# First norm and first experts in one block: exponent set by GpSimd, router weights split behind the norm, down weights scaled one step later

## The chip, the cores and the metric

The kernel runs on all 8 cores of one Trainium2 chip, with no communication between them. Each core runs the whole stack of six layers for one batch entry, and the last layers only for its own share of the tokens. The metric is the device time of the slowest core in microseconds (us); lower is better.

## The reference

`x` is (2, 1024, 256) in f32. The residual stack is

```
x = x + 0.5 * L0_ffn(layernorm(x))      # experts: this case
x = x + L0_attn(layernorm(x))           # softmax attention
x = x + 0.5 * L0_ffn(layernorm(x))      # the same experts again
x = x + 0.5 * L1_ffn(layernorm(x))      # ternary weights
x = x + L1_attn(layernorm(x))           # squared attention
x = x + 0.5 * L1_ffn(layernorm(x))
```

The expert layer scores each token with `sqrt(softplus(xt @ gate_w.T))`, takes the two best of 8 experts after adding `gate_b`, and sums over the experts `(cw * silu(xt @ w1.T) * (xt @ w3.T)) @ w2.T`, plus one shared expert without a weight. The inner size is 176 for each expert.

## The kernel before

The 1024 tokens of a core stand on 128 partitions in 8 tiles of 256 features. They are worked on in two chunks of 512 tokens (`NCH` = 2, `TPC` = 4 tiles each).

`moe_layer` is two blocks, one behind the other. A block is a set of instruction streams, one for each engine, and it ends with a barrier of all five engines (the rows of its branch instructions have L178). SyncE's stream of a block is only DMA issues.

- **`first_norm`** (first block). SyncE issues `x` (its half), `neghalf` and `identf`, and then `loads`: `w1`, `w3`, `sel`, `w2` (all shown as `w` or `sel`). ScalarE issues its half of `x`, `gate_w`, and six constants of which `iota` and `gate_b` are the last. VectorE computes the statistics of chunk 0, splits the router's weights into three bf16 parts (`route.split_gate`, L309 to L313), computes the statistics of chunk 1, normalizes both chunks (L219) and takes the low halves of the turned activations (L229). GpSimd computes the inverse root of the variance as a power with the exponent tile `neghalf` (L239), behind a wait for `neghalf` and `identf`. TensorE turns the normalized tiles (L250), ScalarE takes the high halves (L261). VectorE's stream ends with a wait for all six constants, `gate_loaded`.
- **`experts`** (second block). SyncE issues `late`, 26 copies that begin with `w_gate_up` (2 MB), the ternary layer's weights, in one piece. TensorE computes the router's scores (L330) and the norm of the router's weights (L723), then goes through `STEPS` = 26 steps: `up(s)` multiplies both chunks' activations with a slice of `w1` and `w3` (L691), `combine(s - 5)` spreads the routing weights (L701), `down(s - 7)` multiplies with `w2` (L713). VectorE runs the route's chain (L362 to L430), `product(s)` (L785), `low` (L793) and `hidden` (L802). ScalarE runs `silu` (L766), `high` (L748), and scales `w2` slice by slice (L775) with `hs.inverse`, which VectorE writes at L612.

The order in each stream is written out by hand, step by step. `beside` adds the preparation of later layers to the steps: at step `LEAD` = 5 ScalarE casts the first piece of `w_gate_up` (L893, L895, L896), and at step 6 TensorE sums it (L903).

Two waits frame what follows:

```
dve.wait_ge(k.gate_loaded, 16 * k.n_gate)        # last in first_norm's VectorE stream
pe.wait_ge(gate_norm_ready, 1)                   # TensorE, ahead of up(0); VectorE sets it at L819
```

Of the kernel before, what the change touches and what calls it, by code (L numbers as in the profile page):

```python
# [8 lines left out]
P = 128  # L9
# [5 lines left out]
D = 256  # L15
KD = D // P
TT = TOK // P

CH = 512
NCH = TOK // CH  # L20
TPC = CH // P
# [3 lines left out]
JC = -(-(E + 1) * INTER // P)  # L25
LEAD = 5
# [136 lines left out]
def first_norm(k, X, PS, identf, neghalf, XH, XL, loads, route):  # L163

    nc = k.nc
    with ExitStack() as ctx:
        stats = k.stats[:, 0:TT, :]
        w = [k.sb(ctx, f"ln_w{i}", [P, TT], F32) for i in range(7)]
        mean, dif, m2, d2, v1, var, rstd = w
        XN = k.sb(ctx, "ln_xn", [P, 2, TPC, D], F32)  # L170
        stat_done = k.sem("stat_done")
        var_ready = k.sem("var_ready")
        rstd_ready = k.sem("rstd_ready")
        xn_ready = k.sem("xn_ready")
        xt_ready = k.sem("xt_ready")
        hi_ready = k.sem("hi_ready")
        evacuated = k.sem("evacuated")
        with nc.Block() as block:  # L178

            @block.sync  # L180
            def _(sp):
                k.load_sync(sp)
                for dst, src, loaded in loads:
                    sp.dma_start(dst, src).then_inc(loaded, 16)

            @block.vector
            def _(dve):
                def tokens(n):
                    dve.wait_ge(k.x_loaded[n], 32)
                    for t in range(TPC * n, TPC * (n + 1)):  # L190
                        token_stats(dve, stats, X, t, stat_done)

                def variance(n):
                    mean, dif, m2, d2, v1, var, _ = (t[:, TPC * n:TPC * (n + 1)] for t in w)
                    st, before = stats[:, TPC * n:TPC * (n + 1), :], (TPC + 6) * n + TPC
                    dve.wait_ge(stat_done, before)
                    dve.tensor_tensor(mean, st[:, :, 1], st[:, :, 4], ALU.add).then_inc(stat_done, 1)
                    dve.tensor_tensor(dif, st[:, :, 1], st[:, :, 4], ALU.subtract).then_inc(stat_done, 1)
                    dve.tensor_tensor(m2, st[:, :, 2], st[:, :, 5], ALU.add).then_inc(stat_done, 1)
                    dve.wait_ge(stat_done, before + 3)  # L200
                    dve.tensor_scalar(mean, mean, 0.5, None, ALU.mult).then_inc(stat_done, 1)
                    dve.tensor_tensor(d2, dif, dif, ALU.mult).then_inc(stat_done, 1)
                    dve.tensor_scalar(v1, m2, 1.0 / D, LN_EPS, ALU.mult, ALU.add).then_inc(stat_done, 1)
                    dve.wait_ge(stat_done, before + 6)
                    dve.scalar_tensor_tensor(out=var, in0=d2, scalar=0.25, in1=v1, op0=ALU.mult, op1=ALU.add).then_inc(var_ready, 1)

                tokens(0)
                variance(0)
                route.split_gate(dve)
                tokens(1)  # L210
                variance(1)

                def normalize(n):
                    dve.wait_ge(rstd_ready, n + 1)
                    if n >= 2:
                        dve.wait_ge(xt_ready, KD * (n - 1))
                    for j in range(TPC):
                        t = TPC * n + j
                        dve.tensor_scalar(XN[:, n % 2, j, :], X[:, t, :], mean[:, t:t + 1], rstd[:, t:t + 1],  # L219
                                          ALU.subtract, ALU.mult).then_inc(xn_ready, 1)  # L220

                normalize(0)
                for n in range(NCH):
                    if n + 1 < NCH:
                        normalize(n + 1)
                    chunk = slice(n * CH, (n + 1) * CH)
                    for d in range(KD):
                        dve.wait_ge(hi_ready, KD * n + d + 1)
                        dve.tensor_tensor(XL[:, d, chunk], PS[:, KD * (n % 2) + d, 0:CH], XH[:, d, chunk],  # L229
                                          ALU.subtract).then_inc(evacuated, 1)  # L230
                dve.wait_ge(k.gate_loaded, 16 * k.n_gate)

            @block.gpsimd
            def _(pool):
                pool.wait_ge(k.norm_loaded, 16 * k.n_norm)
                for n in range(NCH):
                    half = slice(TPC * n, TPC * (n + 1))
                    pool.wait_ge(var_ready, n + 1)
                    pool.tensor_tensor(rstd[:, half], var[:, half], neghalf[:, 0:TPC], ALU.pow).then_inc(rstd_ready, 1)  # L239

            @block.tensor
            def _(pe):
                pe.wait_ge(k.norm_loaded, 16 * k.n_norm)
                for n in range(NCH):
                    pe.wait_ge(xn_ready, TPC * (n + 1))
                    if n >= 2:
                        pe.wait_ge(evacuated, KD * (n - 1))
                    for d in range(KD):
                        for j in range(TPC):
                            mm = pe.transpose(PS[:, KD * (n % 2) + d, j * P:(j + 1) * P],  # L250
                                              XN[:, n % 2, j, d * P:(d + 1) * P], identf[:, :])
                        mm.then_inc(xt_ready, 1)

            @block.scalar
            def _(act):
                k.load_scalar(act)
                for n in range(NCH):
                    chunk = slice(n * CH, (n + 1) * CH)
                    for d in range(KD):
                        act.wait_ge(xt_ready, KD * n + d + 1)  # L260
                        act.activation(XH[:, d, chunk], PS[:, KD * (n % 2) + d, 0:CH],  # L261
                                       ACT.Copy).then_inc(hi_ready, 1)


class Route:
# [59 lines left out]
    def scores(self, pe, XH, XL, n=None):  # L325
        sel, _, _ = self.part(n)
        for t in range(sel.start, sel.stop):
            for s, src in enumerate((XH, XL)):
                for d in range(KD):
                    mm = pe.matmul(self.G2[:, t * PARTS * E:(t + 1) * PARTS * E], src[:, d, t * P:(t + 1) * P],  # L330
                                   self.gate[:, d, :, :], start=(s == 0 and d == 0), stop=(s == 1 and d == 1))
        mm.then_inc(self.scores_ready, 1)
# [282 lines left out]
def experts(k, X, PS, XH, XL, W, C, stat_done, beside, route, CWT, squared=None, late=()):  # L615
# [11 lines left out]
    with ExitStack() as ctx:  # L627
# [36 lines left out]
        with nc.Block() as block:  # L664

            if late:
                @block.sync
                def _(sp):
                    for dst, src, loaded in late:
                        sp.dma_start(dst, src).then_inc(loaded, 16)  # L670

            @block.gpsimd
            def _(pool):
                if squared is not None:
                    hs.root(pool, C["neghalf"])
                for s in range(STEPS + LEAD):
                    beside.run("pool", s, pool)

            @block.tensor
            def _(pe):  # L680
# [37 lines left out]
                if squared is not None:  # L718
                    pe.wait_ge(route.gate_ready, 1)
                route.scores(pe, XH, XL)  # L720
# [22 lines left out]
            def _(act):  # L743
# [10 lines left out]
                if squared is not None:  # L754
                    act.wait_ge(k.experts_loaded, 32)
                    square(0)
                for s in range(STEPS + LEAD):
# [11 lines left out]
                    if LEAD <= s < LEAD + JC and squared is not None:  # L769
                        c = s - LEAD  # L770
                        w2 = W["w2"][:, c, :]
                        if c == 0:
                            act.wait_ge(k.down_loaded, 32)
                            act.wait_ge(hs.ready, 1)
                        act.activation(w2, w2, ACT.Copy, scale=hs.inverse[:, c:c + 1]).then_inc(w2_ready, 1)  # L775
# [4 lines left out]
            def _(dve):  # L780
# [2203 lines left out]
def moe_layer(k, X, PS, C, W, XH, XL, norm, beside, loads, late):  # L2984

    with ExitStack() as ctx:
# [4 lines left out]
        first_norm(k, X, PS, C["identf"], C["neghalf"], XH, XL, loads, route)  # L2991
        experts(k, X, PS, XH, XL, W, C, norm.stat_done, beside, route, CWT, (W2, squares_ready), late)
# [255 lines left out]
```

## Time and profile before

| | |
|---|---|
| median of 3 runs | 575.88 us (575.67 to 576.11) |
| the profiled execution's own time | 578.17 us |
| its span, core 6, the slowest | 576.4 us |
| spans of the 8 cores | 570.2 to 576.4 us |
| TensorE busy in the span | 509.2 us (88%) |
| VectorE, ScalarE, GpSimd busy | 428.3, 356.8, 185.7 us |

The span runs from the first to the last instruction of a core; the own time is that of the whole execution and is 1.8 us longer. Times in the views count from the span's start. A row of the timeline is start, duration, engine, line, operation, output and inputs, and, where the engine stood idle before it, in brackets how long and what ended that. Engines whose name ends in q are the queues that issue: SPq and ACTq for DMAs.

### The profile page before, as it was taken

Reading aid. Unit: us, or ns where it says so; the run is one execution under the profiler, and the core shown is the slowest. Engines: PE = TensorE matmul, PEld = TensorE weight load, DVE = VectorE, ACT = ScalarE, POOL = GpSimd, SP = SyncE. Lnnn points to the kernel's source line nnn. Section 1 sums busy time; section 2 is a strip of 40 time slices with the busy share of each in tenths; the row PEclk is TensorE's granted clock in tenths of the full one; section 3 lists DMA queues with packets and bytes.
Section 4 is the critical chain, followed back from the end, with each engine's and each line's share of the span. In section 5 each row is a group of like instructions: output and inputs, shape, how many; then the busy total and the mean of one; then the engine's idle time right before and its main releaser. Section 6 shows DMA issues by size and latency. Waiting matters only on the chain. (4 is left out here: it accounts for less than half of the span.)

```text
span 576.4 us, 10280 instructions; the slowest of 8 cores (570.2 to 576.4 us)
## 1 busy us (share of the span) xinstructions
PE 509.2 (88%) x3814; PEld 250.1 (43%) x3814; DVE 428.3 (74%) x921; ACT 356.8 (62%) x528; POOL 185.7 (32%) x224
## 2 busy tenths in 40 slices
PE   0789999878899899999999998999987997999965
PEld 0435655441312223323323354654564554846544
DVE  4677888666898799999997637879876675664244
ACT  0657774431647587887887885673454866766724
POOL 1010102210037676776564520016602544200004
PEclk9999999995759799999999999999999999999979
DMA  7690000023310000000000000000004300000000
GB/s 215 204 289 5 1 1 1 1 52 90 94 48 1 1 1 2 1 1 2 2 2 3 1 1 1 1 1 1 1 1 103 135 1 0 1 1 2 3 0 18
DMA packets 16288, 18.63 MB, mean 32 GB/s; under 512 B 7992, under 2 KB 13784, under 8 KB 15984
## 3 DMA queue, kind: packets, MB, share of 16 engines
q1 hardware_dynamic: 14688, 17.26, 10.0%
q10 hardware_dynamic: 1552, 0.73, 0.5%
q8 instruction: 30, 0.49, 0.4%
q14 instruction: 18, 0.15, 0.1%
HBM read 16.34 MB, written 1.57 MB: 31 GB/s over the span
## 5 line engine op out<-in xcount | busy, mean ns | idle before, releaser
L1749 DVE TENSOR_REDUCE maxima<-banks 128x1 f32<-128x512 f32 x256 | 159.2, 680 | 17.5 <-PE banks L1585 16.5
L1721 ACT ACTIVATE pt<-banks 128x1024 f32<-128x1024 f32 x128 | 129.0, 1025 | 40.9 <-PE banks L1607 37.0
L1585 PE MATMUL banks<-k_stack,q_stack 48*128 48x512 f16 x256 | 89.8, 428 | 3.9 <-DVE maxima L1749 3.0
L1622 PE MATMUL banks<-pt,v_aug 128*32 128x256 f32 x1024 | 82.1, 402 | 0.0
L1607 PE MATMUL banks<-q_stack,k_stack 58*128 58x512 f16 x256 | 71.6, 403 | 0.0
L1585 PEld LDWEIGHTS banks<-k_stack,q_stack 48*128 48x128 f16 x256 | 21.0, 95 | 72.0 <-DVE maxima L1749 48.8
L1798 POOL TENSOR_TENSOR pt<-pt,own 128x512 f32<-128x512 f32 x32 | 40.7, 1279 | 23.6 <-ACT pt L1721 23.6
L691 PE MATMUL banks<-x_high,w 128*128 128x512 f16 x104 | 40.4, 389 | 1.0 <-DVE moe_s L785 0.8
L2064 PE MATMUL banks<-x_high,w 128*128 128x512 f16 x104 | 39.5, 379 | 1.2 <-DVE w_gate_up L2156 1.2
L691 PE MATMUL banks<-x_low,w 128*128 128x512 f16 x104 | 40.3, 387 | 0.0
L2064 PE MATMUL banks<-x_low,w 128*128 128x512 f16 x104 | 39.4, 379 | 0.0
L1622 PEld LDWEIGHTS banks<-pt,v_aug 128*32 128x32 f32 x1024 | 21.7, 110 | 40.6 <-issue 29.6
L995 PE MATMUL banks<-x_high,wq_ternary 128*128 128x512 f16 (+1 forms) x88 | 30.6, 357 | 2.6 <-DVE ff_h L1107 1.6
L1068 POOL TENSOR_TENSOR ff_ss<-ff_ss,ff_sq 128x512 f32<-128x512 f32 (+1 forms) x21 | 24.6, 1171 | 24.2 <-ACT ff_sq L1040 24.1
L995 PE MATMUL banks<-x_low,wq_ternary 128*128 128x512 f16 (+1 forms) x88 | 30.5, 357 | 0.0
L2124 ACT ACTIVATE w_gate_up<-banks 128x512 f32<-128x512 f32 x26 | 15.5, 595 | 24.0 <-PE banks L2064 23.8
L2084 PE MATMUL banks<-w,q_scale 128*128 128x256 bf16 x208 | 27.1, 273 | 3.7 <-DVE q_scale L2160 2.2
L1107 DVE SCALAR_TENSOR_TENSOR ff_h<-banks,ffn_scale,ff_s 128x512 f32<-128x512 f32 (+1 forms) x22 | 14.4, 653 | 20.1 <-PE banks L995 13.4
L713 PE MATMUL banks<-w,moe_h_halves 128*128 128x256 bf16 x208 | 27.1, 273 | 1.9 <-DVE moe_h_halves L793 1.5
L785 DVE TENSOR_TENSOR moe_s<-banks,moe_s 128x512 f32<-128x512 f32 x26 | 17.9, 687 | 12.0 <-ACT moe_s L766 11.4
L2156 DVE TENSOR_TENSOR w_gate_up<-banks,w_gate_up 128x512 f32<-128x512 f32 x26 | 17.9, 687 | 11.3 <-ACT w_gate_up L2124 7.8
L1018 PE MATMUL banks<-wq_ternary,ff_h_halves 128*128 128x256 bf16 x160 | 21.6, 273 | 4.4 <-DVE ff_h_halves L1077 2.8
(402 smaller groups left out, 1004.0 us busy)
## 6 DMA issues: line engine op xcount, KB each, us to landing
w<-in_w SPq DMA_DIRECT2D x3, 832.0 KB, 13.5
w_gate_up<-in_w_gate_up SPq DMA_DIRECT2D x1, 2048.0 KB, 10.3
v_aug<-in_zeros SPq DMA_DIRECT2D x4, 512.0 KB, 6.3
q_stack<-qk_parts SPq DMA_DIRECT2D x18, 64.0 KB, 2.2
w_proj<-in_w_proj SPq DMA_DIRECT2D x1, 1024.0 KB, 9.6
q_stack<-in_zeros SPq DMA_DIRECT2D x2, 512.0 KB, 7.6
k_stack<-qk_parts SPq DMA_DIRECT2D x12, 48.0 KB, 2.0
x<-in_x ACTq DMA_DIRECT2D x2, 256.0 KB, 6.1
```

The costliest lines, as they stand in the source:

```text
L691: mm = pe.matmul(PS[:, bank, :], w[:, d, cols], src[:, d, n * CH:(n + 1) * CH], start=(d == 0 and q == 0), stop=(d == 1 and q == 1))
L713: mm = pe.matmul(Y[:, j, :], HP[:, b, part, j * P:(j + 1) * P], W["w2"][:, c, :], start=(c == 0 and part == 0 and j % 2 == 0), stop=(c == ...
L995: mm = pe.matmul(PS[:, bank, 0:CH], GU[:, d, cols_at(off + c * P, P)], src[:, d, n * CH:(n + 1) * CH], start=(d == 0 and q == 0), stop=(d ...
L1068: pool.tensor_tensor(SS[:, n % 2, :], SS[:, n % 2, :], SQ[:, b, :], ALU.add).then_inc(ss_ready, 1)
L1585: pe.matmul(PS[:, bank["max", a], :], QS[rows, pair, half * CH + i * P:half * CH + (i + 1) * P], KS[rows, pair // 2, kh * CH:(kh + 1) * CH ...
L1607: pe.matmul(PS[:, 2 * j + e, :], KS[rows, unit, s * P:(s + 1) * P], QS[rows, 2 * unit + j, half * CH:(half + 1) * CH], start=True, stop=Tr ...
L1622: mm = pe.matmul(PO[32 * g:32 * g + 32, cols], VA[:, ev % NKV, key_tile(r), :], PT[:, r % PT_BUF, g, cols], start=(st == 0 and piece == 0) ...
L1721: act.activation(PT[:, r % PT_BUF, 2 * j:2 * j + 2, :], PS[:, 2 * j:2 * j + 2, :], ACT.Exp).then_inc(exp_done, 1)
L1749: dve.tensor_reduce(M[:, p, e * TPC + i:e * TPC + i + 1, kh], PS[:, bank["max", a], :], X_AX, ALU.max).then_inc(max_done, 1)
L1798: pool.tensor_tensor(tile, tile, L["own"][:, :].unsqueeze(1).broadcast_to([P, GRP, P]), ALU.mult).then_inc(own_masked, 1)
L2064: mm = pe.matmul(PS[:, bank, :], w[:, d, cols], src[:, d, n * CH:(n + 1) * CH], start=(d == 0 and q == 0), stop=(d == 1 and q == 1))
L2084: mm = pe.matmul(Y[:, j, :], HP[:, b, part, j * P:(j + 1) * P], W["w2"][:, c, :], start=(c == 0 and part == 0 and j % 2 == 0), stop=(c == ...
```

## The change

`first_norm` no longer opens a block. It returns its five streams, and `experts` runs each at the head of its own stream, so that one block is left. With it go four moves:

- GpSimd sets a small tile to -0.5 and uses it as the exponent; its wait for `neghalf` and `identf` comes behind both powers.
- VectorE splits the router's weights behind `normalize(1)` and ahead of the low halves, and no longer between the statistics of the two chunks.
- TensorE's scores wait for the low halves chunk by chunk (`ready=head.added`) and for the split weights.
- ScalarE scales slice `c` of `w2` at step `LEAD + 1 + c` and no longer at `LEAD + c`.

The wait for `gate_loaded` stays where it was in VectorE's order. The core of the diff (the rest is the same text at another indentation):

```diff
-                tokens(0)
-                variance(0)
-                route.split_gate(dve)
-                tokens(1)
-                variance(1)
+        tokens(0)
+        variance(0)
+        tokens(1)
+        variance(1)
...
+            if n + 1 < NCH:
+                normalize(n + 1)
+                route.split_gate(dve)
...
+        dve.wait_ge(k.gate_loaded, 16 * k.n_gate)
+    def gpsimd(pool):
+        pool.memset(exponent[:, :], -0.5).then_inc(exponent_set, 1)
+        pool.wait_ge(exponent_set, 1)
...
+            pool.tensor_tensor(rstd[:, half], var[:, half], exponent[:, :], ALU.pow).then_inc(rstd_ready, 1)
+        pool.wait_ge(k.norm_loaded, 16 * k.n_norm)
...
+    return Engines(tensor, scalar, vector, gpsimd, sync, evacuated)
...
             @block.sync
             def _(sp):
+                head.sync(sp)
                 for dst, src, loaded in late:
                     sp.dma_start(dst, src).then_inc(loaded, 16)
...
+                head.tensor(pe)
+                pe.wait_ge(route.gate_ready, 1)
+                route.scores(pe, XH, XL, ready=head.added)
...
+                head.scalar(act)
+                act.wait_ge(k.experts_loaded, 32)
+                square(0)
...
-                    if LEAD <= s < LEAD + JC and squared is not None:
-                        c = s - LEAD
+                    if LEAD < s <= LEAD + JC and squared is not None:
+                        c = s - LEAD - 1
...
+                head.vector(dve)
```

In `Route.scores` the added lines are:

```diff
+            if ready is not None and t % TPC == 0:
+                pe.wait_ge(ready, KD * (t // TPC + 1))
```

**SyncE's stream, at the seam of the two blocks.** Names are the destinations of the copies. Before:

```order
L184 DMA w_124<-in_w 128x3328
L184 DMA w_125<-in_w 128x3328
L184 DMA sel<-in_sel 128x1664
L184 DMA w_127<-in_w 128x3328
L178 UNCONDITIONAL_BRANCH
L667 UNCONDITIONAL_BRANCH [waits barrier_Pool_Activation_PE_DVE_SP_release]
L670 DMA w_gate_up<-in_w_gate_up 128x4096
L670 DMA wq<-in_wq 128x512
```

And now:

```order
L182 DMA w_124<-in_w 128x3328
L182 DMA w_125<-in_w 128x3328
L182 DMA sel<-in_sel 128x1664
L182 DMA w_127<-in_w 128x3328
L670 DMA w_gate_up<-in_w_gate_up 128x4096
L670 DMA wq<-in_wq 128x512
```

Nothing stands between the issue of `w2` and that of `w_gate_up` any more.

**VectorE's stream, at the same seam** (`gate_squares` is the first step of the norm of the router's weights, `rt_sc` the first of the route's chain). Before:

```order
L229 TENSOR_TENSOR x_low<-banks,x_high 128x512 [waits hi_ready_241] x4
L178 UNCONDITIONAL_BRANCH [waits gate_constants_loaded_176]
L779 UNCONDITIONAL_BRANCH [waits barrier_Pool_Activation_PE_DVE_SP_release]
L818 TENSOR_TENSOR gate_squares<-gate_w 128x16
L819 TENSOR_REDUCE gate_norm<-gate_squares 128x1 [waits route_step_216]
L362 TENSOR_REDUCE rt_sc<-banks 128x64 [waits gate_scores_ready_215]
```

And now:

```order
L226 TENSOR_TENSOR x_low<-banks,x_high 128x512 [waits hi_ready_243] x4
L820 TENSOR_TENSOR gate_squares<-gate_w 128x16 [waits gate_constants_loaded_176]
L821 TENSOR_REDUCE gate_norm<-gate_squares 128x1 [waits route_step_216]
L362 TENSOR_REDUCE rt_sc<-banks 128x64 [waits gate_scores_ready_215]
```

The barrier has gone, and the wait for the six constants stands ahead of `gate_squares` itself.

**ScalarE's stream, at step 5** (`moe_s` is `silu`, `w_127` a slice of `w2`, `wq_ternary` the cast of the first piece of `w_gate_up`). Before:

```order
L766 ACTIVATE moe_s<-banks 128x512 [waits gate_ready_249] x4
L775 ACTIVATE w_127<-w_127,moe_inverse 128x256 [waits moe_scale_ready_33,down_weights_loaded_178]
L893 ACTIVATE wq_ternary<-w_gate_up 128x512 [waits w_ffn_loaded0_179]
L895 ACTIVATE w_gate_up<-wq_ternary 128x512 [waits q_cast_185]
L896 ACTIVATE w_gate_up<-wq_ternary 128x512
L766 ACTIVATE moe_s<-banks 128x512 [waits gate_ready_249]
L748 ACTIVATE moe_h_halves<-moe_h 128x512 [waits h_ready_254]
```

And now:

```order
L767 ACTIVATE moe_s<-banks 128x512 [waits gate_ready_251] x4
L895 ACTIVATE wq_ternary<-w_gate_up 128x512 [waits w_ffn_loaded0_179]
L897 ACTIVATE w_gate_up<-wq_ternary 128x512 [waits q_cast_185]
L898 ACTIVATE w_gate_up<-wq_ternary 128x512
L767 ACTIVATE moe_s<-banks 128x512 [waits gate_ready_251]
L749 ACTIVATE moe_h_halves<-moe_h 128x512 [waits h_ready_256]
L776 ACTIVATE w_127<-w_127,moe_inverse 128x256 [waits moe_scale_ready_33,down_weights_loaded_178]
```

The scaling, with its wait for `hs.ready` (`moe_scale_ready`), now stands behind three passes of the ternary cast, a `silu` and a `high`.

## Rows read from the trace of the kernel before

**Rows 1.** Cores, the slowest: span and mean granted TensorE clock
```profile
core 6: 576.4 us, clock 0.951
```

**Rows 2.** Busy time by stretch, 70 to 80 us: PE, PEld, DVE, ACT, POOL
```profile
70.00:80.00 10.00, 10.00 (x61) 5.71 (x60) 8.64 (x14) 8.16 (x17) 0.00 (x0) 1.00 0.00 0
```

**Rows 3.** Timeline, the seam between the two blocks
```profile
18.51 0.69 DVE L229 TENSOR_TENSOR x_low<-banks,x_high 128x512 f16<-128x512 f32 x1 [0.16 <-ACT x_high L261]
20.98 0.33 SPq L670 DMA_DIRECT2D w_gate_up<-in_w_gate_up  x1
21.00 1.59 ACT L752 ACTIVATE weight_squares<-w 128x1664 bf16<-128x1664 bf16 x1 [2.52 <-PEq L178]
21.02 0.17 DVE L818 TENSOR_TENSOR gate_squares<-gate_w 128x16 f32<-128x16 f32 x1 [1.82 <-PEq L178]
21.88 0.56 PE L723 MATMUL banks<-gate_norm,neghalf 128*128 128x1 f32 x2
22.07 0.36 DVE L362 TENSOR_REDUCE rt_sc<-banks 128x64 f32<-128x192 f32 x1 [0.66 <-PE banks L330]
...
23.11 0.63 PE L691 MATMUL banks<-x_high,w 128*128 128x512 f16 x1
25.98 0.38 PE L691 MATMUL banks<-x_high,w 128*128 128x512 f16 x1
```

**Rows 4.** Timeline, ScalarE's last issue of the first block
```profile
5.30 1.08 ACTq L139 DMA_DIRECT2D gate_b<-in_gate_b  x1
```

**Rows 5.** DMA issues: KB each, median us from issue to landing
```profile
w_gate_up<-in_w_gate_up SPq DMA_DIRECT2D x1, 2048.0 KB, 10.3
gate_b<-in_gate_b ACTq DMA_DIRECT2D x1, 32.0 KB, 15.2
```

**Rows 6.** DMA queues, 9 to 15 us: packets, MB (q1 SyncE's, q10 ScalarE's)
```profile
q1 hardware_dynamic: 322, 1.61, 85.4%
q10 hardware_dynamic: 328, 0.06, 5.6%
```

**Rows 7.** DMA queues, 16 to 20 us
```profile
q1 hardware_dynamic: 155, 0.77, 46.2%
q10 hardware_dynamic: 339, 0.09, 9.4%
```

**Rows 8.** DMA queues, 23 to 30 us, the transfer of w_gate_up
```profile
q1 hardware_dynamic: 126, 2.06, 92.7%
```

**Rows 9.** Timeline, the norm
```profile
9.55 0.18 DVE L309 CAST gate_parts<-gate_w 128x16 bf16<-128x16 f32 x1 [0.80 <-DMA gate_w<-in_gate_w]
9.78 1.03 POOL L239 TENSOR_TENSOR ln_w<-ln_w,neghalf 128x4 f32<-128x4 f32 x1 [9.35 <-DMA identf<-in_identf]
12.68 2.83 DVE L219 TENSOR_SCALAR ln_xn<-x,ln_w,ln_w 128x256 f32<-128x256 f32 x8
14.20 3.65 PE L250 MATMUL banks<-identf,ln_xn 128*128 128x128 f32 x16 [14.20 <-DVE ln_xn L219]
```

**Rows 10.** Timeline, steps 5 to 7 of the experts
```profile
36.14 0.60 ACT L766 ACTIVATE moe_s<-banks 128x512 f32<-128x512 f32 x1 [2.14 <-PE banks L691]
39.65 0.51 ACT L775 ACTIVATE w<-w,moe_inverse 128x256 bf16<-128x256 bf16 x1 [2.92 <-DVE moe_inverse L612]
40.07 0.61 ACT L893 ACTIVATE wq_ternary<-w_gate_up 128x512 bf16<-128x512 f32 x1
40.40 0.39 PE L701 MATMUL banks<-cwt,sel 128*128 128x512 bf16 x1 [0.68 <-DVE moe_h L802]
41.40 0.39 PE L903 MATMUL banks<-w_gate_up,group 128*128 128x512 bf16 x1 [0.61 <-ACT w_gate_up L895]
41.77 0.58 ACT L766 ACTIVATE moe_s<-banks 128x512 f32<-128x512 f32 x1
42.38 0.69 DVE L785 TENSOR_TENSOR moe_s<-banks,moe_s 128x512 f32<-128x512 f32 x1 [2.04 <-ACT moe_s L766]
43.72 1.05 PE L713 MATMUL banks<-w,moe_h_halves 128*128 128x256 bf16 x8 [0.21 <-DVE moe_h_halves L793]
```

More of the change, by code:

```diff
@@ L160, in token_stats @@
                         X[:, cols_at(t, 1), :].rearrange("p t d -> p (t d)")).then_inc(done, 1)
[L163 to L205, printed above, removed]
-                tokens(0)
-                variance(0)
-                route.split_gate(dve)
-                tokens(1)
-                variance(1)
[L213 to L262, printed above, removed]
@@ L323, in fields, with scores @@
         return {name: t[:, sel, :] for name, t in self.T.items()}
-    def scores(self, pe, XH, XL, n=None):
+    def scores(self, pe, XH, XL, n=None, ready=None):
         sel, _, _ = self.part(n)
         for t in range(sel.start, sel.stop):
+            if ready is not None and t % TPC == 0:
+                pe.wait_ge(ready, KD * (t // TPC + 1))
             for s, src in enumerate((XH, XL)):
@@ L612, in power, with experts @@
         dve.reciprocal(self.inverse[:, :], self.scale[:, :]).then_inc(self.ready, 1)
-def experts(k, X, PS, XH, XL, W, C, stat_done, beside, route, CWT, squared=None, late=()):
+def experts(k, X, PS, XH, XL, W, C, stat_done, beside, route, CWT, head, squared, late):
     nc = k.nc
@@ L664, in experts, with _ @@
         with nc.Block() as block:
[L666 to L670, printed above, removed]
+            @block.sync
+            def _(sp):
+                head.sync(sp)
+                for dst, src, loaded in late:
+                    sp.dma_start(dst, src).then_inc(loaded, 16)
             @block.gpsimd
             def _(pool):
+                head.gpsimd(pool)
                 if squared is not None:
@@ L716, in down @@
                     mm.then_inc(halves_used, 1)
-                if squared is not None:
-                    pe.wait_ge(route.gate_ready, 1)
-                route.scores(pe, XH, XL)
+                head.tensor(pe)
+                pe.wait_ge(route.gate_ready, 1)
+                route.scores(pe, XH, XL, ready=head.added)
                 if squared is not None:
@@ L752, in square @@
                     act.activation(W2[:, 1, d, :], W["w3"][:, d, :], ACT.Square).then_inc(squares_ready, 1)
-                if squared is not None:
-                    act.wait_ge(k.experts_loaded, 32)
-                    square(0)
+                head.scalar(act)
+                act.wait_ge(k.experts_loaded, 32)
+                square(0)
                 for s in range(STEPS + LEAD):
@@ L2990, in moe_layer @@
         squares_ready = k.sem("weight_squares_ready")
-        first_norm(k, X, PS, C["identf"], C["neghalf"], XH, XL, loads, route)
-        experts(k, X, PS, XH, XL, W, C, norm.stat_done, beside, route, CWT, (W2, squares_ready), late)
+        head = first_norm(k, ctx, X, PS, C["identf"], XH, XL, loads, route)
+        experts(k, X, PS, XH, XL, W, C, norm.stat_done, beside, route, CWT, head, (W2, squares_ready), late)
 def place_hidden_scale(k, beside, fs, squares, WQ, C, bank, proj, route, squared):
```

73 lines of the change are left out of this document (added).

## The prediction

> **What bounds the kernel now.** I first read the cores: core 6 is the slowest [rows 1], and the trace of it is what I argue from. The own time of that execution, 578.17 us, is 1.8 us over its span of 576.4 us and 2.3 us over the median of 575.88 us. The sum below is a difference; I work it out in that execution and apply it to the median. About 0.2% (1.2 us) is what a measurement of this kernel can tell from no change.
>
> Then the busy time by stretch: from about 50 us on TensorE is busy without a gap, for instance 10.00 of 10 us in [rows 2]. The layers behind are cut off by barriers. So a shift at the head of the expert layer passes to the end at its full size, once it has reached TensorE in that stretch. Nothing later in the kernel changes.
>
> The timeline of the seam [rows 3] shows the head. VectorE's last low half ends at 18.51 + 0.69 = 19.20 us; all engines start again between 20.98 and 21.02. VectorE's wait of 1.82 us looks like the price of a barrier, but it isn't. VectorE's stream ends with the wait for six constants, and `gate_b`, the last, is issued at 5.30 [rows 4] and lands 15.2 us later [rows 5], at 20.5. The barrier itself costs some 0.5 us of the 1.82, the landing the rest. **So the point from which the experts start is a small DMA on ScalarE's queue**, and everything depends on when it lands after the change. I call this moment G; G is 20.5 before.
>
> **What sets G.** The counts of packets in the DMA queues tell it. From 9 to 15 us SyncE's queue q1 moves 322 packets of 1.61 MB, ScalarE's q10 328 packets of 0.06 MB [rows 6]: packet for packet the same, though q1's are 25 times as large. The 16 DMA engines thus take one packet of one queue and one of the other in turn, whatever their size. From 16 us on q1 has 155 packets left (until `w2` is in), q10 has 339 [rows 7]: 184 more, or 11.5 for each DMA engine. Before, those 11.5 run after q1 has gone dry, at once, and the constants land at 20.5.
>
> **The change, part by part.**
>
> 1. *SyncE's late copies move up.* Both the barrier and the idle time of SyncE's queue between its last issue and 20.98 go, so `w_gate_up` is issued right behind `w2`, at about 5 us, with 25 more copies. q1 doesn't go dry. Its next packets are those of `w_gate_up`: 126 packets with 2.06 MB in 7 us [rows 8], that is 16.4 KB each, 8 for each DMA engine, and 18 packets a us over 16 engines or 0.89 us each. The 11.5 small packets that q10 still has on each engine now take turns with them, and since 11.5 is more than 8, the last one passes when `w_gate_up` is through. q1's last 155 packets at 322 / 6 = 54 a us take 2.9 us from 16.0: 18.9. Then 8 x 0.89 = 7.1 us: 26.0. I add 0.5 us for the slowest of the 16 engines and the semaphore: **G = 26.5**, 6.0 us later. Bounds: below, G stays 20.5 (nothing is held up); above, `w_gate_up`'s whole time from issue to landing, 10.3 us [rows 5], behind 18.9, so G = 29.2. I take 26.5 since it is made of the same packets on the same queues.
>
> 2. *The seam.* Before, VectorE has `rt_sc` at 22.07, 1.57 us after G: 0.5 for the barrier, then the scores on TensorE. After, the scores are computed long before (see 3), and behind G only `gate_squares` and its sum stand ahead of `rt_sc`, two steps of 0.2 us and a start of 0.05: G + 0.46 = 26.96. The chain of the route begins **4.9 us later** than at 22.07. Queued behind VectorE's wait are the route's whole chain and all products; TensorE waits for `gate_norm_ready` ahead of `up(0)`, so it can't fill the gap either; ScalarE has squared `w3` by then (1.59 us, hidden) and waits for the route's `nab`. From `rt_sc` to about 39.6 us VectorE's chain has hardly a gap, so the shift holds its size through steps 0 to 5.
>
> 3. *The norm.* The power no longer waits until 9.78 for `identf` [rows 9]. The split began at 9.55 after 0.80 us of waiting for `gate_w` [rows 9], and its five steps of 0.2 us stood ahead of the statistics of chunk 1; both go from there, so the first normalized tile comes 1.8 us earlier than at 12.68, at about 10.9. The split now takes its 1.0 us while TensorE turns the tiles, and the low halves end near 17.4 for 19.20. Cover: this ends in the wait for G, so it is worth nothing. Without that wait it would be worth its 1.8 us. The scores, 1 us on TensorE, move into the same hole. The memset of the exponent lies in GpSimd's idle time of 9.35 us [rows 9].
>
> 4. *TensorE's clock.* The first matmuls of the experts take 0.63 us at 23.11, later ones 0.38 at 25.98 [rows 3]; the granted clock reads 1.00 in both stretches, the durations are those of the 1.2 and the 2.4 GHz level, and TensorE had stood idle from 17.85, the end of the turns [rows 9], until about 21.0. After, it stands idle for about 9 us and starts on the low level again. If the low stretch lasts as long from its restart, one or two more matmuls fall into it: up to 0.4 us on TensorE, hidden, as TensorE waits for VectorE ahead of `up(5)`. I take 0, and 0.4 for the upper end.
>
> 5. *The down weights one step on.* Before, ScalarE has finished `silu(5)` at 36.74, then sits 2.92 us until VectorE has written the scale, scales `w2`, and only then does the ternary casts and `silu(6)`, at 41.77; VectorE waits 2.04 us for that and TensorE 0.61 for the cast [rows 10]. After, the three passes run at 36.74 to 38.5, and `silu(6)` at about 38.9 when TensorE has its input. `product(6)` then follows `hidden(0)`, for whose end at 40.3 TensorE's `combine(1)` waited [rows 10], and starts there for 42.38. TensorE finds the sums ready behind `combine(1)` (40.40 + 0.39, issue 0.2 later) and starts `up(7)` at about 40.8 for 41.6. Its eight matmuls of 0.22 us end at 42.57, and `down(0)` starts directly behind them for 43.72, since its halves (`high` 0.6 us, `low` 0.7 us behind 40.4) are ready at 41.7: **1.15 us earlier**. Behind that TensorE is full. The slices of `w2` are scaled right behind `high` of the same step, 0.5 us, while `low` takes 0.68 on VectorE: `down` doesn't wait longer. The first cast needs `w_gate_up`, which is in at about 26. Bounds: 0 (TensorE finds another wait) and 2.0, VectorE's own wait at 42.38.
>
> Sum: + 4.9 - 1.15 = **+3.7 us**: 578.17 to 581.9 in this execution, 575.88 to 579.6 in the median.
>
> **A rule against the counts.** The counts of [rows 6] are equal also if the engines switch after whole copies, as every copy there has about nine packets on each DMA engine. The Trainium skill (DMA: Bandwidth & Descriptors, section Queues, rings and completion order) says that a DMA engine goes round its queues and drains a whole packet, typically 9 to 17 descriptors, from one ring before it switches. By that rule, where only `gate_b` is left on an engine its nine would pass in one go, ahead of `w_gate_up`, and the result would be that of rival B.
>
> **Rivals.**
>
> - *B: the constants aren't held up (faster).* If the small packets of `gate_b` pass in a bunch, G stays at 20.5; `rt_sc` comes at 20.96 for 22.07, -1.1 us, and with -1.15 of step 5 the kernel takes 575.88 - 2.25 = 573.6 us. It decides below G = 21.6. For it: the ambiguity of equal counts. Against it: 184 packets too many are 11.5 on an engine, more than the nine of one copy, so some engines still have part of `iota` as well, and one late engine of 16 is enough to hold the semaphore.
> - *C: in between.* Some engines let several small packets through for each large one: G of 22 to 24, -0.8 to +1.3 us, 575.1 to 577.2.
> - *D: as forecast, but step 5 is worth nothing,* since with other stalls gone TensorE waits for something else at `down(0)`: 575.88 + 4.9 = 580.8.
> - That the change doesn't do what it says is excluded for the order of the streams; the saving of the barrier is real, but only 0.5 us of the wait of 1.82.
>
> **How the numbers follow.** Forecast 0.60, D 0.12, B 0.17, C 0.11 (half of it within 0.2%, the rest split). That gives slower 0.75, the same 0.07, faster 0.18. With G from 25, where no engine is slower than the mean and the last 155 packets go faster, to its bound of 29.2, and step 5 at 1.15 or 0, forecast and D span about 578 to 582. The range of 575.0 to 582.0 holds these and C, and leaves out B.
>
> **What will show it.** In the profile after: the issue of `w_gate_up` at about 5 us; `gate_b`'s time from issue to landing near 21 us for 15.2; VectorE idle for some 9 us ahead of `gate_squares`, ended by a DMA; `rt_sc` at 27; q10's packets spread until 26. The low halves should end near 17.4. At step 5 ScalarE's wait for `moe_inverse` should be gone or short, and `down(0)` should start 3.7 us later than at 43.72, near 47.5. It is wrong if `gate_b` lands before 22, or if TensorE has a wait in the expert steps that it hadn't before.

## The result, and the profile after

The changed kernel takes 580.97 us in the median of 4 runs (580.37 to 582.07), the kernel before beside it 576.00 us; the ratio is 1.0086 [1.0066, 1.0106]. A second set of runs gave 581.46 for 577.15 us, ratio 1.0073 [1.0051, 1.0095]. The change makes the kernel slower by some 4.2 to 5.0 us where 3.7 us were forecast; 579.6 was 1.4 us below the first median. Some executions ran four cores or more at a lower clock and took several per cent longer; the ratios leave them out, which leaves three of ten for `after_warm`.

The profiled execution took 580.37 us; its slowest core is core 2.

```profile
core 2: 578.1 us, clock 0.942
```

The DMA issues, with KB each and median us from issue to landing, answer to [rows 5]:

```profile
w_gate_up<-in_w_gate_up SPq DMA_DIRECT2D x1, 2048.0 KB, 21.6
iota<-in_iota ACTq DMA_DIRECT2D x1, 32.0 KB, 18.8
gate_b<-in_gate_b ACTq DMA_DIRECT2D x1, 32.0 KB, 21.6
```

`gate_b` needs 21.6 us for 15.2. The queues of the DMA engines (packets, MB, share) in three stretches, 9 to 15, 16 to 20 and 20 to 22 us:

```profile
q1 hardware_dynamic: 296, 1.48, 83.1%
q10 hardware_dynamic: 295, 0.05, 4.5%
...
q1 hardware_dynamic: 171, 1.39, 96.6%
q10 hardware_dynamic: 171, 0.05, 5.2%
...
q1 hardware_dynamic: 39, 0.64, 95.9%
q10 hardware_dynamic: 40, 0.01, 2.1%
```

The first pair is as in [rows 6]. The third is what the forecast rested on: 39 packets with 0.64 MB are 16.4 KB each, the rows of `w_gate_up`, and q10 passes 40 in the same time. It is so on all eight cores: the two counts of a core lie between 30 and 43 and never more than three apart. Before, q10 moved 339 packets in the 4 us where it now moves 171 [rows 7].

The timeline of the seam (start, duration, engine, line, operation, idle time before and what ended it) answers to [rows 3, 4]:

```profile
4.60 1.13 SPq L670 DMA_DIRECT2D w_gate_up<-in_w_gate_up  x1
4.84 1.00 ACTq L139 DMA_DIRECT2D gate_b<-in_gate_b  x1
...
8.24 1.41 DVE L159 BATCH_NORM_STATS2 token_stats<-x 128x6 f32<-128x256 f32 x4 [1.13 <-DMA x<-in_x]
10.46 2.83 DVE L215 TENSOR_SCALAR ln_xn<-x,ln_w,ln_w 128x256 f32<-128x256 f32 x8
16.29 0.69 DVE L226 TENSOR_TENSOR x_low<-banks,x_high 128x512 f16<-128x512 f32 x1 [0.16 <-ACT x_high L257]
26.44 0.17 DVE L820 TENSOR_TENSOR gate_squares<-gate_w 128x16 f32<-128x16 f32 x1 [9.46 <-DMA gate_b<-in_gate_b]
26.65 0.17 DVE L821 TENSOR_REDUCE gate_norm<-gate_squares 128x1 f32<-128x16 f32 x1
26.74 0.35 DVE L362 TENSOR_REDUCE rt_sc<-banks 128x64 f32<-128x192 f32 x1
26.88 0.59 PE L724 MATMUL banks<-gate_norm,neghalf 128*128 128x1 f32 x2 [9.28 <-DVE gate_norm L821]
```

The norm is done at 16.98, 2.2 us earlier than in [rows 3]; core 6 of [rows 3] was late, and in the mean of the eight cores the gain is 1.6 us (17.16 for 18.75). Then VectorE stands idle for 9.46 us, and TensorE for 9.28 us behind it, for a copy of 32 KB. The wait that hid behind the barrier's branch in [rows 3] now carries its own name. It ends at 26.44 = 4.84 + 21.6.

Steps 5 to 7 of the experts, same columns, answer to [rows 10]:

```profile
38.58 0.17 DVE L586 COPY moe_scale_tmp<-banks 128x13 f32<-128x13 f32 x1 [0.99 <-PE banks L578]
41.94 0.60 ACT L767 ACTIVATE moe_s<-banks 128x512 f32<-128x512 f32 x1 [1.95 <-PE banks L692]
42.43 0.62 ACT L895 ACTIVATE wq_ternary<-w_gate_up 128x512 bf16<-128x512 f32 x1
44.68 0.60 ACT L767 ACTIVATE moe_s<-banks 128x512 f32<-128x512 f32 x1 [0.45 <-PE banks L692]
46.05 0.68 DVE L786 TENSOR_TENSOR moe_s<-banks,moe_s 128x512 f32<-128x512 f32 x1
46.20 0.39 PE L702 MATMUL banks<-cwt,sel 128*128 128x512 bf16 x1 [0.69 <-DVE moe_h L803]
46.42 0.38 PE L905 MATMUL banks<-w_gate_up,group 128*128 128x512 bf16 x1
46.71 0.49 ACT L776 ACTIVATE w<-w,moe_inverse 128x256 bf16<-128x256 bf16 x1
48.36 1.04 PE L714 MATMUL banks<-w,moe_h_halves 128*128 128x256 bf16 x8
```

ScalarE's 2.92 us, VectorE's 2.04 us and TensorE's 0.61 us of [rows 10] are gone, `down(0)` starts behind `up(7)` without a wait. But VectorE has a wait that it hadn't before, 0.99 us for TensorE's sums at L578. The stretch 27 to 33 us (busy time of PE, PEld, DVE, ACT, POOL; then the granted clock, the DMA share, GB/s) says why:

```profile
27.00:33.00 6.00, 6.00 (x16) 2.40 (x17) 5.00 (x20) 5.08 (x7) 0.00 (x0) 0.50 1.02 321
```

The granted clock is 0.50, the 1.2 GHz level, for all six microseconds behind the 9.3 us of idle time.

Since cores differ, the comparisons below take three moments from the timelines of all eight cores and average them: `rt_sc`, `down(0)`, and the layer's end (the start of the next layer's first matmul, on `k_high` and `sel_k`).

| mean of 8 cores, us | rt_sc | down(0) | layer's end | rt_sc to down(0) |
|---|---|---|---|---|
| before | 21.34 | 43.13 | 121.66 | 21.79 |
| after | 26.50 | 47.48 | 125.43 | 20.98 |
| after, second set | 27.74 | 48.77 | 126.72 | 21.03 |

### The profile page after: what moved, and what is told of

It is laid out like the page before. It is cut to its first block and busy times, and to the rows that moved or that the text cites. A ratio compares the mean times of both kernels' runs of the same rounds, so it can differ in the third digit from the quotient of the medians.

```text
span 578.1 us, 10269 instructions; the slowest of 8 cores (574.8 to 578.1 us)
## 1 busy us (share of the span) xinstructions
PE 507.7 (88%) x3814; PEld 250.6 (43%) x3814; DVE 428.1 (74%) x921; ACT 356.8 (62%) x528; POOL 185.2 (32%) x225
## 5 line engine op out<-in xcount | busy, mean ns | idle before, releaser
L1751 DVE TENSOR_REDUCE maxima<-banks 128x1 f32<-128x512 f32 x256 | 159.3, 681 | 15.2 <-PE banks L1587 14.0
L1624 PE MATMUL banks<-pt,v_aug 128*32 128x256 f32 x1024 | 80.8, 396 | 0.1
L1800 POOL TENSOR_TENSOR pt<-pt,own 128x512 f32<-128x512 f32 x32 | 40.6, 1274 | 20.9 <-ACT pt L1723 20.9
L1624 PEld LDWEIGHTS banks<-pt,v_aug 128*32 128x32 f32 x1024 | 21.6, 109 | 39.2 <-issue 28.3
L2086 PE MATMUL banks<-w,q_scale 128*128 128x256 bf16 x208 | 27.1, 273 | 3.7 <-DVE q_scale L2162 2.3
L714 PE MATMUL banks<-w,moe_h_halves 128*128 128x256 bf16 x208 | 27.1, 273 | 1.4 <-DVE moe_h_halves L794 1.3
L1020 PE MATMUL banks<-wq_ternary,ff_h_halves 128*128 128x256 bf16 x160 | 21.6, 273 | 4.9 <-DVE ff_h_halves L1079 3.0
L767 ACT ACTIVATE moe_s<-banks 128x512 f32<-128x512 f32 x26 | 15.3, 591 | 16.9 <-PE banks L692 16.9
## 6 DMA issues: line engine op xcount, KB each, us to landing
w_gate_up<-in_w_gate_up SPq DMA_DIRECT2D x1, 2048.0 KB, 21.6
```

The lines of the kernel that those rows point to most:

```text
L714: mm = pe.matmul(Y[:, j, :], HP[:, b, part, j * P:(j + 1) * P], W["w2"][:, c, :], start=(c == 0 and part == 0 and j % 2 == 0), stop=(c == ...
L1020: mm = pe.matmul(Y[:, j, :], HP[:, b, part, j * P:(j + 1) * P], PR[:, c, :], start=(c == 0 and part == 0 and j % 2 == 0), stop=(c == FC - ...
L1624: mm = pe.matmul(PO[32 * g:32 * g + 32, cols], VA[:, ev % NKV, key_tile(r), :], PT[:, r % PT_BUF, g, cols], start=(st == 0 and piece == 0) ...
L1751: dve.tensor_reduce(M[:, p, e * TPC + i:e * TPC + i + 1, kh], PS[:, bank["max", a], :], X_AX, ALU.max).then_inc(max_done, 1)
L1800: pool.tensor_tensor(tile, tile, L["own"][:, :].unsqueeze(1).broadcast_to([P, GRP, P]), ALU.mult).then_inc(own_masked, 1)
L2086: mm = pe.matmul(Y[:, j, :], HP[:, b, part, j * P:(j + 1) * P], W["w2"][:, c, :], start=(c == 0 and part == 0 and j % 2 == 0), stop=(c == ...
```

## The experiments

All ratios are to the kernel before, run beside it.

**1. `hold_late`: SyncE waits for the constants.** The first step undone by a wait, at the place where the barrier had been.

```diff
                 head.sync(sp)
+                sp.wait_ge(k.gate_loaded, 16 * k.n_gate)
                 for dst, src, loaded in late:
```

> The changed kernel, with one wait added on SyncE: the late copies are issued only when the six constants have landed (gate_loaded), as the barrier did before. Theory (the constants are held up by the 16 KB packets of w_gate_up): gate_b lands 15 us after its issue again, at about 20.5 us, rt_sc comes 0.3 us later at about 20.8 for 26.74, and the kernel takes 580.97 - 6 = about 575 or less; with the matmuls at the low clock gone as before 573.5 (573 to 575). Rival (the merged block itself is slower, or TensorE's longer idle time costs most of it): gate_b lands early, but the kernel stays above 578. Rival 2 (the copies don't matter, the constants are late for another reason): gate_b still lands near 26, and the kernel stays at 581.

Measured: 574.21 us, ratio 0.9954 [0.9939, 0.9969]. `gate_b` lands 13.2 us from issue and `w_gate_up` in 8.4 us; `rt_sc` is at 19.87, `down(0)` at 41.07. One wait on an engine that computes nothing turns a loss of 0.9% into a gain of 0.5%. The early issue of the late copies was the whole loss.

**2. `move_wait`: the late copies stay early, VectorE waits later.** The wait for the constants goes from the head to the first choice of an expert, where they are first read.

```diff
-        dve.wait_ge(k.gate_loaded, 16 * k.n_gate)
...
                 square(0)
+                dve.wait_ge(k.gate_loaded, 16 * k.n_gate)
                 route.choose(dve, "bi", "oh1")
```

> The changed kernel, with VectorE's wait for the six constants moved from ahead of gate_squares to ahead of the first choice (the first use of gate_b). The late copies still go out early. Theory: gate_b still lands near 26 us, rt_sc comes at about 17.5, the chain stops again ahead of rt_bi until 26.4; rt_bi comes at 26.5 for 31.32, 4.8 us earlier, so about 576.2; the low clock is over by then. Rival (TensorE's restart at the low clock, not the route's chain, sets the products): less than 2 us are gained, 579 or more.

Measured: 577.18 us, ratio 1.0011 [0.9998, 1.0025]; `rt_sc` 17.65, `down(0)` 44.18, `gate_b` 20.9 us from issue; q1 and q10 move 165 and 165 packets from 16 to 20 us, 41 and 40 from 20 to 22. `rt_sc` comes 8.9 us earlier than in the changed kernel, `down(0)` only 3.3 us. The timeline of core 0 shows what eats the rest:

```profile
27.02 0.23 DVE L392 TENSOR_TENSOR rt_bi<-rt_wt,gate_b 128x64 f32<-128x64 f32 x1 [3.35 <-DMA gate_b<-in_gate_b]
...
28.57 0.69 DVE L785 TENSOR_TENSOR moe_s<-banks,moe_s 128x512 f32<-128x512 f32 x1
29.32 0.61 PE L691 MATMUL banks<-x_high,w 128*128 128x512 f16 x1 [4.93 <-DVE moe_s L785]
...
37.51 0.63 PE L691 MATMUL banks<-x_high,w 128*128 128x512 f16 x1
```

The first product is queued behind VectorE's wait; TensorE, which had the 2.4 GHz level, runs out of free banks, idles 4.93 us and starts again at 0.61 to 0.63 us a matmul, still so at 37.51. The expected 4.8 us are 4.3 by the two ratios and 3.3 at the layer's end (122.13 for 125.43): neither the theory's size nor the rival's less than 2 us, and the theory's remark that the low clock is over by then was wrong.

**3. `both`: the edits of 1 and 2 together.**

> The changed kernel with both edits: late copies held until the constants are in, and VectorE's wait moved to ahead of the first choice. Theory: gate_b lands at about 20.5, rt_sc comes at about 17.5 for 22.07 in the kernel before, the choice at about 22 needs no wait, so the steps begin 4 us earlier than in the kernel before; with the down weights' 0.8 us and some 0.6 us behind it 576.0 - 5.5 = 570.5 (569.5 to 572). Rival (something else gates the steps, such as w1 and w3 landing near 17 or TensorE at the low clock): 573 or more.

Measured: 573.06 us, ratio 0.9934 [0.991, 0.9957], and repeated in more rounds as `both_again`. `rt_sc` 17.69, `down(0)` 38.24, the layer's end 116.20, 5.5 us earlier than before. The profile gives the expected 5.5 us; the ratio, put on 576.0 us, gives 572.2 us, just above the expected 569.5 to 572, and 570.5 us in `both_again`. The seam, core 6:

```profile
17.20 0.69 DVE L226 TENSOR_TENSOR x_low<-banks,x_high 128x512 f16<-128x512 f32 x1 [0.16 <-ACT x_high L256]
17.81 0.17 DVE L820 TENSOR_TENSOR gate_squares<-gate_w 128x16 f32<-128x16 f32 x1
18.55 0.36 DVE L361 TENSOR_REDUCE rt_sc<-banks 128x64 f32<-128x192 f32 x1 [0.37 <-PE banks L329]
19.99 0.33 SPq L670 DMA_DIRECT2D w_gate_up<-in_w_gate_up  x1
```

Norm and experts follow each other without a hole. Here the earlier norm is worth something at last: on the mean of the cores `rt_sc` at 17.69 lies ahead of 18.75, where the low halves end in the kernel before.

**4. `small_packets`: `w_gate_up` in eight copies, its packets 2 KB instead of 16 KB.** If the queues take turns packet for packet, the size of the other queue's packets decides how long the constants take.

```diff
-    late = [(raws[0][1][:, :, :], dram[raws[0][0]], k.raw_loaded[0])]
+    late = [(raws[0][1][:, i, :], dram[raws[0][0]][:, i, :], k.raw_loaded[0]) for i in range(Ternary.GATE_UP)]
```

> The changed kernel, with w_gate_up loaded by 8 copies of one piece each, so that a packet is 2 KB and no longer 16 KB; same bytes, same queue, still issued early. Theory (the DMA engines take one packet of each queue in turn): the 11 or so packets that q10 has left on each engine pass in about 11 x 0.12 = 1.3 us, gate_b lands at about 20 to 21 us and the kernel takes about 574 to 576. Rival (the two queues share by bytes or time, or q10 simply ranks behind q1): gate_b lands when w_gate_up is through again, near 26 us, and the kernel stays at 580 to 581.

Measured: 576.47 us, ratio 0.9996 [0.9977, 1.0015]; `gate_b` lands 16.1 us from issue; `rt_sc` 22.28, `down(0)` 43.43. The queues from 16 to 20 and from 20 to 22 us, core 0:

```profile
q1 hardware_dynamic: 320, 0.87, 84.5%
q10 hardware_dynamic: 237, 0.06, 6.4%
...
q1 hardware_dynamic: 380, 0.69, 95.8%
q10 hardware_dynamic: 36, 0.01, 1.8%
```

The bytes are the same, and 4.2 of the 5.2 us at `rt_sc` are gone. One thing besides the packets has changed: the eight issues take SyncE from 6.3 to 13.2 us on this core, where the single one was done at 5.7 in the changed kernel. They are all out before the last packets of `w2` pass, so `w_gate_up` still follows `w2` while the constants are on their way: q1 is busy for 84.5% and 95.8% of the two stretches. From 20 us on q10 is nearly through, and q1 passes 380 packets. That q1's bytes or its rank hold the constants back, which would have kept `gate_b` near 26 us, is out.

**5. `before_w2_only`: step 5 on the kernel before.**

```diff
-                    if LEAD <= s < LEAD + JC and squared is not None:
-                        c = s - LEAD
+                    if LEAD < s <= LEAD + JC and squared is not None:
+                        c = s - LEAD - 1
```

> The kernel before with one part of the change alone: the down weights are scaled one step later. Theory: ScalarE's wait of 2.92 us for the scale goes to a place where nothing queues behind it, down(0) starts about 1.15 us earlier, and the kernel takes 574.6 to 575.2 for 576.0. Rival (TensorE waits for something else at down(0), the step is worth nothing): within 0.3 us of 576.0.

Measured: 575.33 us, ratio 0.9956 [0.9939, 0.9973]. From `rt_sc` to `down(0)` 20.56 for 21.79 us, 1.23 us less; to the layer's end 98.76 for 100.32, 1.56 less. The ratio stands for 2.5 us, more than the expected 0.8 to 1.4 us, but its interval begins at 1.6; the size of the step is read from the profiles.

**6. `after_w2_undone`: the same edit backwards, on the changed kernel.**

> The changed kernel with the down weights scaled at the old step. Theory: 0.8 to 1.4 us slower than the changed kernel, about 582.0. Rival (in the merged block the step is hidden): 581.0, no difference.

Measured: 583.43 us, ratio 1.0096 [1.0066, 1.0125]. From `rt_sc` to `down(0)` 21.97 us for 20.98 in the changed kernel, to the layer's end 100.25 for 98.93: the step is worth 1.0 and 1.3 us there, within the expected 0.8 to 1.4. The ratio alone can't show it, as its interval overlaps the changed kernel's.

**7. `before_late_early`: all 26 late copies issued in the first block of the kernel before.**

```diff
-                for dst, src, loaded in loads:
+                for dst, src, loaded in loads + route.late:
```

> The kernel before, with the late copies issued in the first block, right behind w2, and nothing else changed: two blocks, barrier, old norm, old exponent. Theory: gate_b lands near 26 to 26.5 us, the barrier ends 0.5 us later, rt_sc comes at about 28 for 22.07, and the kernel takes about 581.5 to 582.5. Rival (the slowdown comes from the merged block): no more than 577.

Measured: 591.63 us, ratio 1.0244 [1.0208, 1.028], well above what was expected. `gate_b` behaves as foreseen (22.4 us from issue), but something else ends the block. SyncE's issues and VectorE, core 3:

```profile
12.29 4.23 SPq L184 DMA_DIRECT2D q_tiles<-in_q_tiles  x1
16.57 2.29 SPq L184 DMA_DIRECT2D sel_k<-in_sel_k  x1
18.91 5.91 SPq L184 DMA_DIRECT2D sel_q<-in_sel_q  x1
...
33.88 1.55 SPq L184 DMA_DIRECT2D causal<-in_causal  x1
...
35.84 0.18 DVE L818 TENSOR_TENSOR gate_squares<-gate_w 128x16 f32<-128x16 f32 x1 [17.55 <-PEq L178]
```

Issuing isn't free once much is queued: three issues take 2 to 6 us each where most take some 0.6, the last one ends at 35.4, and the barrier waits for SyncE as for any engine. The changed kernel has the same slow issues (`sel_q` 6.03 us), but there is no barrier behind them, and VectorE's wait ends with `gate_b`.

**8. `before_wgu_early`: only `w_gate_up` issued in the first block.** The clean form of 7.

```diff
-                for dst, src, loaded in loads:
+                for dst, src, loaded in loads + route.early:
...
+        route.early = late[:1]
```

> The kernel before, with only w_gate_up's copy issued in the first block (in the other 25 copies' place ahead of the barrier), the rest left where it is. Theory (w_gate_up's 16 KB packets alone take turns with q10's from about 5 us): gate_b lands near 21 us from issue, rt_sc near 27.5 with the barrier still there, down(0) 5 to 6 us later, total 580.5 to 582. Rival 1 (the whole crowd of late copies is what holds gate_b back): gate_b in 17 us or less, total 577 or less. Rival 2 (SyncE's issue of w_gate_up is itself held up and delays the barrier as with all the late copies): total 585 or more.

Measured: 583.57 us beside 576.97, ratio 1.011 [1.0083, 1.0136]; `gate_b` 22.0 us from issue, `rt_sc` 27.90, `down(0)` 49.63. From 20 to 22 us q1 has 41 packets, q10 42. SyncE's issue of `w_gate_up` takes 0.72 us on this core, so rival 2 is out with rival 1. The direction and the cause are the theory's, the size a little above its upper end: 582.3 us when the ratio is put on 576.0 us, for 580.5 to 582. One copy of 2 MB is enough, without the crowd of small ones; with the barrier still there and step 5 not done it costs 6.5 us at `down(0)`.

**9. `before_norm_only`: the norm's part alone, on the kernel before** (GpSimd sets the exponent, the split behind `normalize(1)`).

> The kernel before, with only the norm's part of the change: GpSimd fills the root's exponent itself and waits for its constants behind the roots, and the router's weights are split behind the norm. Theory (the first block ends on the six constants of q10 whatever the norm does): the scores' low halves end 1 to 2 us earlier, rt_sc and down(0) move by less than 0.3 us, total 576.0, ratio within 0.999 to 1.001. Rival (the norm is on the path): rt_sc 1.5 us or more earlier, total 574.3.

Measured: ratio 0.9991 [0.9976, 1.0007]; `rt_sc` 21.20 for 21.34. On core 6 the last low half starts at 15.96 for 18.51, and VectorE's wait ahead of `gate_squares` grows to 2.59 us for 1.82. The time was only moved into the wait for `gate_b`.

**10. `after_warm`: 36 matmuls whose results nobody reads,** behind the scores' low halves on TensorE.

```diff
                 route.scores(pe, XH, XL, ready=head.added)
+                for i in range(36):
+                    pe.matmul(PS[:, 0, :], XH[:, 0, 0:P], XH[:, 0, 0:CH], start=True, stop=True)
```

> The changed kernel, with 36 matmuls of 128x512 behind the scores' low halves on TensorE, whose results nobody reads (they add work and change no result). In the profile of the changed kernel TensorE idles 9.3 us there, and the first expert's matmuls then take 0.63 us each until 32.8, with `bound` waiting 0.99 us for TensorE. Theory (the low clock behind the long idle time reaches the result): the 0.63-us matmuls go from 7-14 to 0-2, the wait of about 1 us ahead of `bound` goes, down(0) starts 0.5 to 1.0 us earlier relative to rt_sc, total 580.2 or ratio to before 1.007 (0.3 to 1 us below the changed kernel). Rival (hidden behind VectorE's routing, as the prediction's term 4 had it): fewer slow matmuls, down(0) and total as in the changed kernel, 581.0, ratio 1.0086. rt_sc stays at 26.5 in both.

Measured: ratio 1.0051 [1.0023, 1.008], an interval that overlaps the changed kernel's. The same stretch on core 2:

```profile
27.00:33.00 6.00, 5.58 (x26) 2.49 (x26) 5.19 (x21) 4.60 (x6) 0.00 (x0) 1.00 1.01 315
```

The clock is 1.00 for 0.50, no matmul of 0.63 us is left on seven of eight cores, and VectorE's wait ahead of L586 is gone on all of them. From `rt_sc` to `down(0)` 20.54 us for 20.98. So the low clock costs the changed kernel 0.44 us there, just below the theory's 0.5 to 1.0; the total can't tell the two apart. The kernel before pays for its low clock too, on fewer cores. The first row is its core 0, one of the two where VectorE waits for the sums, and the second the changed kernel's core 7, one of four:

```profile
32.94 0.17 DVE L586 COPY moe_scale_tmp<-banks 128x13 f32<-128x13 f32 x1 [0.41 <-PE banks L578]
...
37.45 0.17 DVE L586 COPY moe_scale_tmp<-banks 128x13 f32<-128x13 f32 x1 [1.04 <-PE banks L578]
```

**11. `after_again`: the changed kernel in more rounds.**

> The changed kernel itself once more, in more rounds, beside the next one. In its first profile the expert layer ended 3.8 us later than before (mean of the eight cores), the sum of the prediction, but the median was 5.0 us higher, ratio 1.0086 [1.0066, 1.0106]. Theory (the 1.2 us between them are the scatter of four runs and of the slowest of eight cores): ratio 1.006 to 1.008, mean span of the cores 4 to 4.4 us above before. Rival (something behind the first expert layer costs another 1 us): ratio 1.0086 or more, mean span 5 us above before, and in the profile the time from the end of the first layer to the end of the span above 451.9 for 450.9 before.

Measured: 581.46 us beside 577.15, ratio 1.0073 [1.0051, 1.0095]. By the ratio the theory holds; by the rest neither does as stated: the mean span of the cores is 5.2 us above before, and the time behind the layer's end 451.5 for 450.9, below the rival's bound. What differs between the two profiles of the changed kernel is the landing. `rt_sc` is at 27.74 in this profile, 26.50 in the first, 26.80 in `after_warm` and 27.43 in `after_w2_undone`, while the three profiles with the old order of the copies have 21.34, 21.43 and 21.20.

**12. `both_again`.**

> The changed kernel with SyncE holding the late copies until the six constants are in and VectorE's wait for them moved to the route's choice, once more beside the changed kernel on the same chip. Theory: the layer ends 9.2 us earlier than in the changed kernel (125.43 to 116.20 in the profiles), and two thirds or more of it shows in the slowest core: ratio to before 0.990 to 0.994, 8 us or more below the changed kernel. Rival (the gain is eaten by the slowest core's clock): 0.9945 or more.

Measured: 571.85 us, ratio 0.9905 [0.988, 0.9931], 9.6 us below the changed kernel beside it. The layer's end is at 116.60. It beats both kernels in both sets.

## Why the prediction was right, and where its sizes were off

**The constants (step 1) held.** The forecast was that `gate_b`'s last packets take turns with those of `w_gate_up`, and G = 26.5 for 20.5. It landed at 26.44 on the profiled core. Experiments 1, 4 and 8 show the cause from three sides: held back, split small, and moved alone. As a mean it was 0.3 us low: in four profiles with the early copy `rt_sc` averages 27.1, and 0.3 us ahead of it G = 26.8.

**The seam (step 2)** came out at G + 0.30 for G + 0.46: `rt_sc` doesn't wait for the sum of squares to end. The mean shift of `rt_sc` was +5.16 for +4.9 in the first profile; the four profiles against the three of the old order give 27.12 - 21.32 = +5.8. That is 0.9 us more than forecast, and little of it lies behind the change: the forecast's 26.96 is within 0.2 us of the 27.12 measured. The term that was mis-sized is the one it was taken from. I took 22.07 from core 6, which has the latest `rt_sc` of the eight; the mean of that execution is 21.34, 0.7 us earlier. With the 0.2 us that the steps behind `rt_sc` gained beyond the forecast's 1.15, the sum is 3.7 + 0.9 - 0.2 = +4.4 us, between the 4.2 and 5.0 of the two sets. The time behind the layer's end, 451.3 and 451.5 us for 450.9, adds nothing that can be told from noise: over the fourteen profiles it goes from 449.9 to 452.0, both ends in kernels without the early copies or the merged block (`before_w2_only` and `before_norm_only`).

**The norm (step 3)** was worth nothing, as forecast, and experiment 9 shows it by itself. The low halves ended at 16.98 for 17.4, in the mean at 17.16. On the profiled core the second chunk of `x` limits it now, with 1.13 us of waiting.

**TensorE's clock (step 4) was right in its count and wrong in its cover.** I took one or two more slow matmuls, hidden. The mean of the cores is 9.9 matmuls of 0.63 us for 8.4 before (10.5 in the second set). But they aren't hidden: where a core has more than about ten, the sums of L578 come late and VectorE waits for them, 0.99 us on the profiled core. In the kernel before this happens on two cores, in the changed kernel on four. On the fastest cores, which have no such wait, `rt_sc` to `down(0)` takes 21.65 us before and 20.54 after; the means are 21.79 and 20.98. So the low clock costs 0.14 us before and 0.44 after, and the change adds 0.3 us. It was priced at 0, with 0.4 as the upper end; what failed is the step that said it would be hidden, since TensorE waits for VectorE ahead of `up(5)`.

**The down weights (step 5)** were forecast at -1.15 us. Alone it is -1.23 (experiment 5). From `rt_sc` to `down(0)` the changed kernel gains 0.81: that is -1.11 on the fastest cores (21.65 to 20.54), and the +0.3 of the clock. A further 0.58 us comes by the layer's end, which the forecast didn't have: `down(0)` to the end takes 77.95 us for 78.53. Step 5 alone gives 0.33 of it; the rest, some 0.25, is there in every kernel with the merged block, and its cause wasn't followed.

**The total.** 580.97 us is nearly rival D's 580.8, and that is chance: D has step 5 worth nothing, and experiments 5 and 6 put it at 1.0 to 1.2 us at `down(0)`. The range of 575.0 to 582.0 was wide enough to hold a small gain as well, so the total alone proves little of the mechanism; the landing of `gate_b` and the experiments do.

**Rivals B and C.** The Trainium skill (DMA: Bandwidth & Descriptors, section Queues, rings and completion order) has a DMA engine drain a whole packet of typically 9 to 17 descriptors from one ring before it switches. By that rule the nine or so small packets of `gate_b` on an engine would have passed in one go, which was rival B. The trace disagrees for these copies: 39 records against 40 where one queue's are of 16.4 KB, and 165 against 165 and 41 against 40 in experiment 2. B is out, and C too, as G is above 26 in the mean of each of the four profiles and at 25.26 on the earliest core. With `w_gate_up` issued early it comes back to about 22 only with packets of 2 KB (experiment 4), and that by the same turns.

## What to carry to other kernels

Issuing a large load earlier isn't free, even on another queue: the two queues take turns by packet, so a small copy waits for one long row of the other queue for each packet of its own, and the number of its packets counts, not their bytes. Before a barrier goes, ask which transfers it had kept apart, and put the one wait that is meant on the engine that issues the large load. Moving a compute engine's wait to where the constant is first read took most of the loss away by itself (1.0011 for 1.0086), but it made the kernel faster than before only together with that: 0.9934 and 0.9905, where holding the load alone gave 0.9954.

## What the runs showed of the hardware that was not expected

- An engine's issue of a DMA can itself be held: `sel_q` took 6.03 us on SyncE in the changed kernel, `q_tiles` 3.15, while `w_gate_up` and the copies behind it were under way; most others take 0.4 to 0.8. With the same copies held back (`hold_late`, core 5) none of them takes more than 1.23 us. In a block that ends with a barrier this is on the path: `rt_sc` comes at 36.16 in experiment 7 for 27.90 in experiment 8, 8.3 us later.
- Behind about 9 us of idle time TensorE's granted clock stayed at 0.50 for 6 us of back-to-back matmuls; behind about 3 us (the kernel before, core 6) the row of 22 to 25 us reads 1.00 while single matmuls take 0.63 us, as long as they take where the clock reads 0.50. The durations are the safer reading.

```profile
22.00:25.00 3.00, 3.00 (x11) 1.31 (x10) 2.60 (x11) 2.38 (x4) 0.00 (x0) 1.00 0.53 175
```

- The landing of the held constants varied by over a microsecond between executions (means of 26.2 to 27.4), that of the free ones by 0.2 us at `rt_sc` in the three profiles with the old order. A wait behind a contended transfer costs precision as well as time.
